# Channel products in an even flow across batches, with a second z array, and two whole ranges in place of three

## What was changed

The channel products of every strip are made two units ahead also across a batch's end: those of the next batch's strip 0 in unit 6, of strip 1 in unit 7. A second array, z_wrap, takes the place of the stash and holds both strips of the wrapping unit: strip 7, which ScalarE now copies both to z_wrap and to z, and the shifted strip 0, copied from z right after strip 1 is put. So the sums, the root and the channel matrix of the next batch move up within unit 6, and the split loads of strips 2 and 3 are gone. A unit has row/column products in halves from range 2 on (before from range 3, and from range 2 in unit 7), and from unit 5 of batch 2 on in all ranges (before in unit 6 of batch 2 and in batch 3).

```diff
--- before.py
+++ after.py
@@ -61,13 +61,12 @@
 SHIFT_UNITS = UNITS // 2
 SHIFT_AT = 3
 SUMS_UNIT = UNITS - 2
-SUMS_RANGE = 2
+SUMS_RANGE = 0
 STATS = [(0, 1), (2, 3), (4,), (5,), (6,), (7,), (), ()]
 RS = 4
 ALL = B * UNITS
-FRONT = (RING % UNITS, RING % UNITS + 1)
-FRONT_RANGES = 3
-FRONT_PIECES = 3
+MATRIX_RANGE = 3
+DENSE_FROM = (B - 2, UNITS - 3)
 BEHIND = ((), (), (), (0,), (1, 2, 3, 4))
 BANKS_C, BANKS_HW = 3, 4
 assert TILES == sum(WIDTHS) and max(WIDTHS) * OWN + N1 - OWN <= 512 and SHORT == [4, 9] and PT == 22 * P
@@ -169,7 +168,7 @@
 
         z = sb("z", [P, TILES, QUARTERS * CO])
 
-        stash = sb("stash", [P // 2, TILES, QUARTERS * CO])
+        z_wrap = sb("z_wrap", [P, TILES, QUARTERS * CO])
         records = sb("records", [P, NREC, 6])
         taps_sb = sb("taps_sb", [P, TAPS, NCOEF])
         h_sb = sb("h_sb", [P, TAPS])
@@ -208,14 +207,13 @@
         ones_ready = sem("ones_ready")
         x_loaded = [sem(f"x_loaded{s}") for s in range(RING)]
         part_loaded = {(v, piece): sem(f"part_loaded{v}_{piece}") for v in PART for piece in PART[v]}
-        front_loaded = {u: sem(f"front_loaded{u}") for u in FRONT}
         extra_loaded = sem("extra_loaded")
         extra_used = sem("extra_used")
         resid_loaded = [sem(f"resid_loaded{s}") for s in range(RS)]
         stored = [sem(f"stored{s}") for s in range(RS)]
         last_stored = sem("last_stored")
         c_done = sem("c_done")
-        stashed = sem("stashed")
+        wrap_ready = sem("wrap_ready")
         z_ready = sem("z_ready")
         z_first = sem("z_first")
         hw_done = sem("hw_done")
@@ -232,17 +230,23 @@
 
 
         def c_count(b, k, j):
-            return (b * STRIPS + (0 if k < 2 else k)) * RANGES + (2 * j + k if k < 2 else j) + 1
+            if b == 0 and k < 2:
+                return 2 * j + k + 1
+            return (b * STRIPS + k) * RANGES + j + 1
 
         def z_count(b, k, j):
 
             if (b, k) == (0, 0):
                 return j + 1
-            return c_count(b, k, j) + (b - 1) * RANGES
+            return c_count(b, k, j) - RANGES
 
         def unit_of(g):
             b, r = divmod(g, STRIPS * RANGES)
-            return (b, r % 2, r // 2) if r < 2 * RANGES else (b, *divmod(r, RANGES))
+            return (0, r % 2, r // 2) if b == 0 and r < 2 * RANGES else (b, *divmod(r, RANGES))
+
+        def wrap_count(b, j):
+
+            return (2 * b + 1) * RANGES + j + 1
 
         def hw_count(b, n, j):
             return (b * STRIPS + n) * RANGES + j + 1
@@ -255,15 +259,7 @@
                 if v >= RING:
 
                     sp.wait_ge(c_done, c_count(*divmod(v - RING, UNITS), RANGES - 1))
-                at = PRODUCT0[FRONT_RANGES] * P if v >= RING and v % UNITS in FRONT else 0
-                sp.dma_start(x_ring[v % RING][:, at:], x[v // UNITS, v % UNITS, :, at:]).then_inc(x_loaded[v % RING], 16)
-
-            def load_front(v):
-
-                sp.wait_ge(c_done, c_count(*divmod(v - RING, UNITS), FRONT_RANGES - 1))
-                at = PRODUCT0[FRONT_RANGES] * P
-                sp.dma_start(x_ring[v % RING][:, 0:at], x[v // UNITS, v % UNITS, :, 0:at]
-                             ).then_inc(front_loaded[v % UNITS], 16)
+                sp.dma_start(x_ring[v % RING][:, :], x[v // UNITS, v % UNITS]).then_inc(x_loaded[v % RING], 16)
 
             def load_extra(b):
                 if b >= 1:
@@ -303,9 +299,6 @@
                 if u == 0 and b + 1 < B:
                     load_extra(b + 1)
                 if v + RING < ALL:
-                    if u == 0:
-                        for w in range(2):
-                            load_front(v + RING + w)
                     load_x(v + RING)
                 if v >= 3 and v - 3 + RS < ALL:
                     load_resid(v - 3 + RS)
@@ -374,8 +367,6 @@
 
                 v = b * UNITS + k
                 if j == 0:
-                    if b and k in FRONT:
-                        pe.wait_ge(front_loaded[k], 16 * b)
                     pe.wait_ge(x_loaded[v % RING], 16 * (v // RING + 1))
                     if k == 0:
                         pe.wait_ge(mc_ready, b + 1)
@@ -397,15 +388,18 @@
 
             def in_halves(b, n, j):
 
-                return b + 1 == B or (b, n) == (B - 2, STRIPS - 2) or j >= (2 if n + 1 == STRIPS else 3)
+                return (b, n) >= DENSE_FROM or j >= 2
 
             def rows_columns(b, n, j):
 
                 if (b, n) == (0, 0):
                     pe.wait_ge(z_ready, z_count(0, 0, j))
                     pe.wait_ge(z_first, j + 1)
+                elif n + 1 == STRIPS:
+                    pe.wait_ge(wrap_ready, wrap_count(b, j))
                 else:
                     pe.wait_ge(z_ready, z_count(b, n + 1, j))
+                strips = z_wrap if n + 1 == STRIPS else z
                 g = hw_count(b, n, j) - 1
                 if g >= BANKS_HW:
 
@@ -414,7 +408,7 @@
                 for i in range(WIDTHS[j]):
                     for at in range(0, P, step):
                         mm = nc.tensor.matmul(ps_hw[g % BANKS_HW][at:at + step, i * OWN:i * OWN + N1],
-                                              z[:, FIRST[j] + i, at:at + step], m_hw[:, (n + 1) % 2, :],
+                                              strips[:, FIRST[j] + i, at:at + step], m_hw[:, (n + 1) % 2, :],
                                               start=i == 0, stop=i == WIDTHS[j] - 1, skip_group_check=True)
                 mm.then_inc(hw_done, 1)
 
@@ -445,19 +439,16 @@
                     for j in range(RANGES):
                         if n == SUMS_UNIT and j == SUMS_RANGE and b + 1 < B:
                             moment_sums(b + 1)
+                        if n == SUMS_UNIT and j == MATRIX_RANGE and b + 1 < B:
+                            channel_matrix(b + 1)
                         if (b, n) != (0, 0):
                             rows_columns(b, n, j)
-                        if n + 1 == STRIPS and b + 1 < B:
-
-                            if j == 0:
-                                channel_matrix(b + 1)
-                            for r in ((), (0,), (1,), (2,), (3, 4))[j]:
-                                for k in range(2):
-                                    channels(b + 1, k, r)
-                        if n + 2 < STRIPS:
+                        ahead = b * STRIPS + n + 2
+                        if ahead < ALL:
 
                             for r in (j,) if b + 1 == B else BEHIND[j]:
-                                channels(b, n + 2, r)
+                                channels(*divmod(ahead, STRIPS), r)
+
         @block.scalar
         def _(act):
             act.wait_ge(gmask_loaded, 16)
@@ -471,46 +462,40 @@
                 if k >= 2:
                     act.wait_ge(hw_done, hw_count(b, k - 2, j))
                 elif b:
-                    act.wait_ge(hw_done, hw_count(b - 1, STRIPS - 1, j))
+                    act.wait_ge(hw_done, hw_count(b - 1, STRIPS - 2, j))
                 src = ps_c[(c_count(b, k, j) - 1) % BANKS_C]
                 a, n = k % 2 * 64, WIDTHS[j] * 2
-                to = z[a:a + 64, FIRST[j]:FIRST[j] + WIDTHS[j], :].rearrange("p t (r q c) -> p (t r) q c", r=2, q=2)
-                for q in range(2):
-                    ins = nc.scalar.activation(to[:, :, q, :], src[q * 64:q * 64 + 64, 0:n * CO].rearrange(
-                        "p (n c) -> p n c", c=CO), ACT.Copy)
-                ins.then_inc(z_ready, 1)
+                for of, done in ((z_wrap, wrap_ready), (z, z_ready)) if k + 1 == STRIPS else ((z, z_ready),):
+                    to = of[a:a + 64, FIRST[j]:FIRST[j] + WIDTHS[j], :].rearrange("p t (r q c) -> p (t r) q c", r=2, q=2)
+                    for q in range(2):
+                        ins = nc.scalar.activation(to[:, :, q, :], src[q * 64:q * 64 + 64, 0:n * CO].rearrange(
+                            "p (n c) -> p n c", c=CO), ACT.Copy)
+                    ins.then_inc(done, 1)
 
             def keep_first(b, j):
+
                 act.wait_ge(z_ready, z_count(b, 0, j))
-                t0, t1 = FIRST[j], FIRST[j] + WIDTHS[j]
-                nc.scalar.activation(stash[:, t0:t1, :].rearrange("p t c -> p (t c)"),
-                                     z[0:64, t0:t1, :].rearrange("p t c -> p (t c)"), ACT.Copy).then_inc(stashed, 1)
-
-            def put_kept(b, j):
-
-                act.wait_ge(stashed, b * RANGES + j + 1)
-                act.wait_ge(hw_done, hw_count(b, STRIPS - 2, j))
+                if b:
+                    act.wait_ge(hw_done, hw_count(b - 1, STRIPS - 1, j))
                 t0, t1, c = FIRST[j], FIRST[j] + WIDTHS[j], (QUARTERS - 1) * CO
-                nc.scalar.activation(z[0:64, t0:t1, 0:c], stash[:, t0:t1, CO:], ACT.Copy)
-                nc.scalar.activation(z[0:64, t0:t1, c:], stash[:, t0:t1, 0:CO], ACT.Copy).then_inc(z_ready, 1)
+                nc.scalar.activation(z_wrap[0:64, t0:t1, 0:c], z[0:64, t0:t1, CO:], ACT.Copy)
```

(22 more changed lines are left out.)

## What the kernel has to compute

```python
def _gn(v, G=32, eps=1e-5):
    g = v.reshape(B_, H_, W_, G, C_ // G)
    m = jnp.mean(g, axis=(1, 2, 4), keepdims=True)
    s = jnp.var(g, axis=(1, 2, 4), keepdims=True)
    return ((g - m) / jnp.sqrt(s + eps)).reshape(v.shape)

for axis in range(1, x.ndim):                    # rows, columns, channels
    s, w = jnp.split(out, 2, axis=axis)
    out = _recon_axis(s, w, h0, h1, axis)        # 8-tap filters, upsampled by 2, wrapping
x = x + _L0_conv_ref(_gn(x), L0_conv_h)
```

## Where the time went without the edit

| | before |
|---|---|
| time, median of 3 runs | 422.1 us (420.74 to 422.47) |
| profiled execution, slowest core | 422.1 us (cores 413.9 to 422.1) |
| TensorE products busy | 360.7 us, 85% |
| VectorE busy | 243.2 us, 58% |
| ScalarE busy | 196.2 us, 46% |
| GpSimd busy | 20.3 us, 5% |
| chain that ended last | PE 79%, SyncE's queue 7%, issue 5%, DMA 4%, VectorE 3%, ScalarE 1% |
| moved by DMA | 119.47 MB, mean 283 GB/s |
| granted clock, core 6 | 0.992 |

### Its profile

The page is one execution under the profiler, slowest core; times in us unless marked ns, Lnnn a source line. Parts: engine busy times, 40 slices in busy tenths (PEclk is TensorE's granted clock), DMA queues, the critical chain, the costliest instruction groups (busy, mean ns, idle before and its releaser), DMA issues.

```text
span 422.1 us, 14790 instructions; the slowest of 8 cores (413.9 to 422.1 us)
## 1 busy us (share of the span) xinstructions
PE 360.7 (85%) x6116; PEld 348.7 (83%) x6116; DVE 243.2 (58%) x535; ACT 196.2 (46%) x376; POOL 20.3 (5%) x42
## 2 busy tenths in 40 slices
PE   0000999999998989989999988999988989999996
PEld 0000988999998989989889987999988889999996
DVE  2788647997563519976555429876565412333343
ACT  0010066444445595433437694244437496554561
POOL 0000300000000000000000000000000000000000
PEclk9999999999998999999999999999999999999999
DMA  7999999999999979999999999999996473666525
GB/s 203 323 333 340 314 326 332 323 321 344 279 318 317 309 261 297 339 351 300 326 296 263 331 288 304 331 326 324 333 321 223 127 269 116 236 227 235 209 104 200
DMA packets 17922, 119.47 MB, mean 283 GB/s; under 512 B 2496, under 2 KB 3008, under 8 KB 6976
## 3 DMA queue, kind: packets, MB, share of 16 engines
q1 hardware_dynamic: 13392, 86.01, 66.4%
q0 software_dynamic: 4464, 32.51, 18.9%
HBM read 84.95 MB, written 33.55 MB: 281 GB/s over the span
## 4 chain that ended last, share of the span: by engine, by line
PE 79%; SPq 7%; issue 5%; DMA 4%; DVE 3%; ACT 1%; POOL 1%; DVEq 0%; ACTq 0%; POOLq 0%
PE ps_hw L416 51%; PE ps_c L393 27%; DMA masks_sb<-masks 4%; SPq L286 3%; DVE records L526 2%; SPq L288 2%; ACT z L479 1%; SPq L293 1%; PE ps_stat L355 0%; SPq L294 0%; POOL taps_sb L329 0%; DVE resid L657 0%; DVE z L640 0%; PE ps_stat L370 0%; POOL taps_sb L326 0%
## 5 line engine op out<-in xcount | busy, mean ns | idle before, releaser
L416 PE MATMUL ps_hw<-m_hw,z 128*64 128x112 f32 (+1 forms) x3212 | 241.4, 266 | 9.2 <-issue 8.7
L416 PEld LDWEIGHTS ps_hw<-m_hw,z 128*64 128x64 f32 (+1 forms) x3212 | 224.3, 153 | 15.5 <-issue 10.8
L479 ACT ACTIVATE z<-ps_c 64x448 f32<-64x448 f32 (+1 forms) x310 | 157.1, 507 | 156.2 <-PE ps_c L393 152.3
L657 DVE TENSOR_TENSOR resid<-ps_hw,resid 128x496 f32<-128x496 f32 (+2 forms) x160 | 99.2, 620 | 147.3 <-PE ps_hw L416 145.4
L393 PE MATMUL ps_c<-mc_full,x_ring 115*64 115x96 f32 x2816 | 142.4, 247 | 6.9 <-issue 3.7
L393 PEld LDWEIGHTS ps_c<-mc_full,x_ring 115*64 115x64 f32 x2816 | 129.9, 137 | 11.7 <-issue 10.4
L526 DVE BATCH_NORM_STATS2 records<-x_ring 128x6 f32<-128x512 f32 (+1 forms) x192 | 113.8, 636 | 11.0 <-DMA x_ring<-x 10.8
L347 POOL DMA_DIRECT2D out<-resid x31 | 16.7, 537 | 346.4 <-DVE resid L661 346.4
L355 PE MATMUL ps_stat<-shares,ones 128*128 128x18 f32 (+1 forms) x16 | 3.3, 290 | 29.8 <-DVE shares L568 29.8
L355 PEld LDWEIGHTS ps_stat<-shares,ones 128*128 128x128 f32 x16 | 2.8, 222 | 30.3 <-issue 29.8
L424 PE MATMUL ps_hw<-ones 128*128 128x128 f32 x64 | 10.5, 341 | 10.8 <-DVE records L526 10.8
(11 more groups left out here) (27 smaller groups left out, 23.9 us busy)
## 6 DMA issues: line engine op xcount, KB each, us to landing
resid<-resid_in SPq DMA_DIRECT2D x32, 1024.0 KB, 15.6
out<-resid POOLq DMA_DIRECT2D x31, 1024.0 KB, 11.6
x_ring<-x SPq DMA_DIRECT2D x18, 1408.0 KB, 12.9
x_ring<-x SPq DMA_DIRECT2D x6, 896.0 KB, 11.0
x_ring<-x SPq DMA_DIRECT2D x8, 640.0 KB, 20.0
x_extra<-extra SPq DMA_DIRECT2D x4, 1200.0 KB, 19.1
x_ring<-x SPq DMA_DIRECT2D x6, 768.0 KB, 18.6
x_ring<-x SPq DMA_DIRECT2D x8, 512.0 KB, 17.4
```

The costliest lines, as they stand in the source:

```text
L416: mm = nc.tensor.matmul(ps_hw[g % BANKS_HW][at:at + step, i * OWN:i * OWN + N1], z[:, FIRST[j] + i, at:at + step], m_hw[:, (n + 1) % 2, :] ...
L479: ins = nc.scalar.activation(to[:, :, q, :], src[q * 64:q * 64 + 64, 0:n * CO].rearrange("p (n c) -> p n c", c=CO), ACT.Copy)
L657: ins = nc.vector.tensor_tensor(r, src[:, 0:size], r, ALU.add)
```

## A guess before measuring

TensorE was taken to bound the kernel, carrying 79% of the chain from about 53 us on. From 422.1 us, less 7.1 for halves, plus 6.6 for ScalarE waits, less 3.5 for even flow, gave 418.1 us, range 411 to 426.

## On the chip

The kernel now needs 3.2% more time.

The changed kernel took 437.3 us (median of four runs, 434.2 to 443.4) beside 421.7 us for the kernel before; the ratio is 1.0319, 95% interval 1.0273 to 1.0365. The profiled execution took 434.2 us, its slowest core 432.6 us. A ratio leaves out executions in which one die was slower at a lower clock, here two of the four (the other two took 434.2 and 436.2 us), and of the profile with halves alone, further down, only cores 0 to 3 are read where the text says so, since cores 4 and 5 were granted a clock of 0.92.

A forecast was written before the change was run, and what follows sets the result against it.

The forecast's parts named there:

- The step that failed first: Row/column products: whole tiles fall from 442 to 294, each 0.048 us cheaper in halves, 7.1 us less TensorE work.
- the term: Batch ends: strip 7's double copies on ScalarE delay channel banks, root and scaled matrix, 2.2 us a batch, 6.6 us added.
- The 3.5 us "from an even flow": Around batch ends: gain of 3.5 us, as instruction fetch stalls gathered there shrink with evenly spread channel products.
- The strongest case against: Full DMA engines return the 7.1 us as waits for x; ScalarE stalls lower the clock: 427 us; slower given 0.27.

## Looking back

### Why the prediction was wrong

The change was forecast to take 418 us, range 411 to 426, from 422.1; the kernel took 437.3 us and was slower, at a ratio of 1.0319 (1.0273 to 1.0365). Two parts of the change cost time: row/column products in halves, which were booked as a gain, and the even flow of channel products across batches. Measured alone in the kernel before, the halves cost 2.5% and the flow 1.6%; on top of the flow, the halves cost 1.6% as well. By its middle value the halves are the larger part, though the intervals overlap.

**The main cause: more TensorE instructions while the DMA engines are full.** A product in two halves is faster than a whole one but has twice the instructions, and TensorE's instructions are themselves brought by a DMA queue, which the page shows (50 packets before, 52 after, 0.82 and 0.85 MB). In the middle of the kernel the DMA engines are busy 0.96 of the time, and the additional instructions come late. With only the halves changed in the kernel before, it took 432.8 us instead of 422.6 (ratio 1.0245), and the time in which TensorE waited for nothing but its next instruction rose from 8.0 to 20.3 us a core (mean of cores 0 to 3). Each of the 35 stops of over 1 us on these cores ended 0.9 to 1.5 us after a packet of instructions had landed. With 1.5 of 3.6 MB a unit of traffic taken away from both kernels, those waits were 1.5 and 3.1 us, and the same halves took 410.4 us beside 412.3. So halves by themselves lose nothing in TensorE; what turns their gain into a loss is the traffic. Not shown is whether the instructions wait for the DMA engines or for a memory that those share; the packets themselves took 1.1 to 1.2 us with either traffic, so the delay lies ahead of them. The Trainium skill, "Runtime: NRT & Kernel Launch", section "Instruction fetch mechanics", says that instructions stream in 16 KiB blocks by the sequencer's own DMA queue, which agrees with the 0.82 MB in 50 packets of this page, 16.4 KB each. It also says that the fetch is hidden by the pace of issue; here the measurement decides, and it was not hidden.

**The step that failed first: "148 x 0.048 = 7.1 us less TensorE work, all of it on the path as long as nothing else takes over".** The work did shrink, though less than was put: four ranges of products took 5.76 us instead of 5.95, 0.19 us a unit and not 0.29, about 5 us in all, and with light traffic the products' time fell by 4.9 us. In the whole change it fell by 1.8 us only, from 358.9 to 357.1 us a core, while between 56 and 345 us TensorE spent 9.0 us at 1.2 GHz instead of 4.7. The path was the larger error. The chain of the kernel before held stops such as one of 1.53 us put down to issue, 8.4 us a core in all, and they were read as an effect of uneven batch ends. They were the sign of a second limit next to TensorE's work, the arrival of its instructions; the halves made the kernel 2.5% slower where 7.1 us, 1.7%, were to be gained.

**The second cause: the even flow, 1.6%.** With the old rule for halves and all else changed, the kernel took 432.8 us beside 424.6 (ratio 1.0158, 1.0082 to 1.0233). Strip 7's double copies hold a channel bank and stand ahead of the root of the next batch. This was foreseen in kind, as 0.6 us for a bank and 1.6 us for the matrix in each of three batches, 6.6 us in all. Measured were 1.2 and 1.9 us in batch 0 on core 3; over the middle of the whole change the waits for ScalarE's copies and for the scaled matrix were 11.5 us a core instead of 1.4, so 10.1 us were added and the term was a third too small. Counted from the end of strip 7's first channel product at about 128.2 us, the root was put at 10.2 us, the scaled matrix at 11.2 and TensorE's arrival at 9.6; they came at 11.1, 12.5 and 10.9. So the order of events was right and each a little late. The bank waits were missed most: 4.0 us were added where 1.8 were put.

**The 3.5 us "from an even flow" did not come.** The issue stops around batch ends were to shrink. With the flow alone they did, from 8.4 to 4.0 us a core, but probably because TensorE stood still for ScalarE, which gives instructions time to arrive; with the halves they were 10.4 us.

**Not foreseen: the split loads.** They let the statistics of batch 1's third unit start early. Without them VectorE waited up to 5.0 us for x at 82 us, and unit 1 of batch 0 ended 2.6 us late (mean of eight cores). With these loads back alone the unit ended at 89.8 us, not 91.1, but the kernel took 439.4 us (ratio 1.0429, 1.0333 to 1.0526), so no time came back from them.

**The waits stand in for each other.** With the copies of strip 7 taken out from between the banks and the root, unit 6 fell from 13.4 to 11.1 us in batch 0, but the kernel to 433.5 us only (ratio 1.0288, 1.0219 to 1.0358); with the split loads back as well it took 434.4 us. The waits for ScalarE, the matrix and the residual fell from 13.1 to 4.0 us a core, and issue rose from 10.4 to 14.8. This may also be why the parts alone (2.5% and 1.6%) sum to more than the whole (3.2%), though that difference is within the noise.

**The strongest case against had the right direction and another route.** It said that DMA engines at a share of 1.00 do not follow faster units, that the gain comes back as waits for x, and that each stall lowers the clock: 427 us. The traffic did turn the gain around, but through TensorE's instructions, not through x: TensorE waited for x nowhere in the middle of the kernel. It fell ten microseconds short because it let a full DMA side cancel the gain, while the halves alone cost some ten microseconds beyond it.

What stays open is how the flow's 1.6% divides. Its waits for ScalarE and the matrix are 9.2 us a core above those before, the late unit 1 is 2.8 us, and issue gives 4.4 us back; that sums to 7.6 us and fits the 7.6 us by which its profile stands behind at the end of batch 3's unit 0. But the later copies, which took 5.1 us of those waits away in the whole change, moved the time by 0.3% only, and no run took the earlier matrix apart from the copies.

### What to carry to other kernels

Before a faster product form with more instructions is put in a stretch with full DMA engines, look at the waits put down to issue there: if they are already some per cent of the stretch, instructions are a cost of their own, and a form with fewer instructions can win though it is slower by itself. The same form may pay in a stretch with idle DMA engines: with the lighter traffic it was 3.0 us ahead at the end of batch 3's unit 0. When a small operation on the path of the next stage shares an engine with bulk copies, place it by when its input is ready, and expect that a wait removed at a second limit returns as another wait.

### What the runs showed of the hardware that was not expected

- TensorE's instruction supply depends on the traffic: with 1.5 of 3.6 MB a unit left out, DMA share 0.56 instead of 0.97 on core 0, the issue waits fell from 8.4 to 1.5 us a core, and the kernel before, with all of TensorE's work, took 0.9705 of its time.
- 148 tiles in two products instead of one, 5% more TensorE instructions (6,412 products' instructions instead of 6,116), more than doubled those waits, from 8.0 to 20.3 us a core on cores 0 to 3. With the DMA engines at a share of 0.51 to 0.53 in batch 3, all in halves, 1,170 to 1,197 products were issued in 54 us (22 in a microsecond, against 16 in the middle) with at most 1.1 us of standstill: the sheer rate of issue is no limit there.
- A stop is followed by the lower clock only now and then: with the halves alone, cores 0 to 3 had 35 stops of over 1 us and fell to 1.2 GHz 8 times between 56 and 345 us. In the changed kernel, core 3 had a granted clock of 0.96 from 160 to 200 us and 0.77 from 174.3 to 181.7 us; there, after 1.21 us of issue, the four ranges took 7.39 us instead of 5.76:

```profile
172.22 1.21 issue
173.43 0.88 PE ps_c L384 x16
174.31 7.39 PE ps_hw L410 x76
```
